# 64-channel cross attention by pairs of heads in row and column groups, keys in a ring of tiles, three banks for the projections in turn

**Profile.** The page is one execution under the profiler, slowest core; times in us unless marked ns, Lnnn a source line. Parts: engine busy times, 40 slices in busy tenths (PEclk is TensorE's granted clock), DMA queues, the critical chain, the costliest instruction groups (busy, mean ns, idle before and its releaser), DMA issues. The chain is left out here.

```text
span 2925.6 us, 44232 instructions
## 1 busy us (share of the span) xinstructions
PE 2419.8 (83%) x15232; PEld 1906.1 (65%) x15232; DVE 1556.0 (53%) x3417; ACT 1125.6 (38%) x3043; POOL 553.8 (19%) x786
## 2 busy tenths in 40 slices
PE   5799546669979985787978686979997899699997
PEld 3466322236756765787967333869996466499997
DVE  3566649963443443475556642445554456455555
ACT  4566245522322321352310122433432266455553
POOL 0200119961101103320033211000002322100000
PEclk8899779889989997898988887989997899699998
DMA  2000022210000003413400001422220000133331
GB/s 98 9 2 2 29 90 73 70 44 1 1 1 1 1 1 97 105 36 138 158 37 0 16 0 40 124 73 100 98 71 24 11 8 3 40 110 108 109 103 55
DMA packets 57455, 152.70 MB, mean 52 GB/s; under 512 B 16913, under 2 KB 31861, under 8 KB 55234
## 3 DMA queue, kind: packets, MB, share of 16 engines
q1 hardware_dynamic: 57286, 150.51, 16.3%
HBM read 139.00 MB, written 11.50 MB: 51 GB/s over the span
## 5 line engine op out<-in xcount | busy, mean ns | idle before, releaser
L1898 PE MATMUL ps<-l1a_zc,tables_sb 128*128 128x400 f32 x256 | 109.0, 558 | 96.5 <-POOL l1a_zc L1827 59.7
L1898 PEld LDWEIGHTS ps<-l1a_zc,tables_sb 128*128 128x128 f32 x256 | 47.3, 203 | 158.2 <-POOL l1a_zc L1827 88.2
L553 ACT ACTIVATE l1x_probs<-ps,l1x_nmax 100x361 f32<-100x361 f32 x128 | 72.0, 563 | 202.8 <-DVE l1x_nmax L641 202.8
L1838 POOL TENSOR_TENSOR l1a_dbx<-l1a_dx,l1a_rows 128x400 f32<-128x400 f32 x128 | 130.2, 1051 | 7.2 <-DMA l1a_rows<-l1a_rows_spilled 5.2
L2246 DVE TENSOR_TENSOR l3f_act_out<-l3f_act_out,l3f_gates 128x800 f32<-128x800 f32 x80 | 79.4, 993 | 82.4 <-ACT l3f_act_out L2202 82.4
L641 DVE TENSOR_REDUCE l1x_nmax<-ps 100x1 f32<-100x361 f32 x128 | 68.1, 532 | 94.3 <-PE ps L447 93.8
L2250 DVE TENSOR_TENSOR l3f_hg_low<-l3f_act_out,l3f_hg_high 128x800 fp32r<-128x800 f32 x80 | 79.5, 993 | 62.9 <-ACT l3f_hg_high L2208 62.9
L2090 PE MATMUL ps<-l3f_x_high,l3f_w_high 128*128 128x400 f32 x320 | 111.7, 349 | 0.0
L2089 PE MATMUL ps<-l3f_x_high,l3f_w_low 128*128 128x400 f32 x320 | 111.1, 347 | 0.3 <-DVE l3f_w_low L2180 0.3
L2091 PE MATMUL ps<-l3f_x_low,l3f_w_high 128*128 128x400 f32 x320 | 111.0, 347 | 0.0
L2090 PE MATMUL ps<-l3f_hg_high,l3f_w_high 128*128 128x400 f32 x320 | 110.2, 344 | 0.0
(11 more groups left out here) (643 smaller groups left out, 6728.4 us busy)
## 6 DMA issues: line engine op xcount, KB each, us to landing
l3f_landing<-l_ffn_units SPq DMA_DIRECT2D x40, 513.0 KB, 3.5
l3f_gates<-l3f_gates SPq DMA_DIRECT2D x40, 400.0 KB, 3.5
l2x_a_taps<-l2x_taps_spread SPq DMA_DIRECT2D x8, 1912.5 KB
l2f_landing<-l_ffn_units SPq DMA_DIRECT2D x17, 771.0 KB, 4.2
l1a_rows<-l1a_rows_spilled SPq DMA_DIRECT2D x32, 400.0 KB, 3.4
l1f_gates<-l1f_gates SPq DMA_DIRECT2D x16, 800.0 KB, 4.1
l1f_positions<-l1f_bd SPq DMA_DIRECT2D x16, 621.9 KB
l1f_landing<-l_ffn_units SPq DMA_DIRECT2D x16, 512.0 KB, 3.3
```

What stands on the lines that cost most here:

```text
L553: act.activation(probs[:, n % n_probs, i, 0:nk], scr, ACT.Exp, bias=nmax[:, j, h:h + 1], accum_out=rsum[:, j, h:h + 1]).then_inc(s.exp_don ...
L1838: pool.tensor_tensor(dbx[:, n % BUFS, :], dx[:, j, m, :], rows[:, g % RING, 0, :], ALU.mult).then_inc(s.dbx_ready, 1)
L1898: pe.matmul(y_bank(m), st.ident, zc[:, n % DONE, :], start=(i == 0), stop=(i == NS - 1)).then_inc(s.sum_done, 1)
```

**Timings so far.**

| what | value |
|---|---|
| median of 3 runs | 2917.1 us (2912.78 to 2928.72) |
| the profiled execution | 2927.39 us, its span 2925.6 us |
| TensorE matmul busy, whole span | 2419.8 us (83%) |
| VectorE / ScalarE / GpSimd busy | 1556.0 / 1125.6 / 553.8 us |
| granted TensorE clock, mean of the span | 0.899 |
| first and last scores of this stage | 675.4 us and 1078.3 us |
| 640 to 1100 us: TensorE / VectorE / ScalarE busy | 423.23 / 178.47 / 128.74 us of 460 |
| granted clock, 160 to 310 us (cross attention of layer 0) | 1.00 |
| granted clock, 870 to 885 us (between the two turns) | 0.56 |

**Reference program.**

```python
# B, S, D = 8, 100, 256; KEYS = 361; NUM_HEADS = 16; KEY_SIZE = VALUE_SIZE = 64
def _L1_xattn_ref(query, key, value, Wq, bq, Wk, bk, Wv, bv, Wo, bo):
    q = (query @ Wq + bq).reshape(b, s, NUM_HEADS, KEY_SIZE)
    k = (key @ Wk + bk).reshape(b, key.shape[1], NUM_HEADS, KEY_SIZE)
    v = (value @ Wv + bv).reshape(b, value.shape[1], NUM_HEADS, VALUE_SIZE)
    logits = jnp.einsum('bshd,bShd->bhsS', q, k) / np.sqrt(KEY_SIZE)
    weights = jax.nn.softmax(logits, axis=-1)
    attn = jnp.einsum('bhsS,bShd->bshd', weights, v).reshape(b, s, NUM_HEADS * VALUE_SIZE)
    return attn @ Wo + bo

x = _layernorm(x + _L1_xattn_ref(x, ctx_1024, ctx_1024, ...))
```

**Modification.** The stage gets a function of its own, `wide_heads`, and runs all 8 batches unrolled, with no loop and no barrier inside. It takes two heads per slot. Their scores are two matmuls on rows 0 to 63 and 64 to 127 of TensorE (`tile_position=(64 * i, 0)`), each with the queries of its own head, so the zero-padded copy is gone; they fill two banks, which the next pair uses again once both exponentials are done. The values are the weights of the second product now, two heads in columns 0 to 63 and 64 to 127 (`tile_position=(0, 64 * r)`), so the outputs come out with their channels on the partitions and aren't turned; they are multiplied by the inverse sums, which GpSimd widens and TensorE spreads over the partitions ("inv"). VectorE takes one maximum instruction for both heads and copies one turned tile, ScalarE the other. Keys are projected two slots ahead into a ring of four tiles, values by half batches, queries for two batches at once. All projections and other side work go through three banks in turn. The bias of v is carried through the output weights once, ahead of the first slot.

```diff
+def wide_heads(nc, st, name, w, bias):
+
+    H, HD, PAIRS, T = 16, 64, 8, 3
+    rows = [min(KROWS, KEYS - t * KROWS) for t in range(T)]
+    T_BANK, O_BANK, SIDE, SIDES = 2, 4, 5, 3
+    K_RING = 4
+    PER_HALF = PAIRS // 2
+    VW = PER_HALF * P
+    pairs = B * PAIRS
+    halves = 2 * B
+    items = {p: [[], [], []] for p in range(-3, pairs + 2 * PAIRS)}
+    for p in range(2, pairs):
+        items[p - 2][0].append(("k", p, 0))
+    for half in range(1, halves):
+        for t in range(T):
+            items[PER_HALF * half - 2 + t][1].append(("v", half, t))
+    for jj in range(1, B // 2):
+        for g in range(PER_HALF):
+            items[PAIRS * (2 * jj - 1) + 2 * g + 2][2].append(("q", jj, g))
+    for half in range(halves):
+        items[PER_HALF * (half + 1) + 2][1].append(("inv", half, 0))
+    for j in range(B):
+        items[PAIRS * (j + 1) + 4][2].append(("y", j, 0))
+        items[PAIRS * (j + 1) + 7][2].append(("turn_x", j, 0))
+    last_slot = max(p for p in items if any(items[p]))
+    front = [("k", 0, 0), ("q", 0, 0), ("k", 1, 0)] + [("v", 0, t) for t in range(T)] + [("q", 0, g) for g in range(1, PER_HALF)]
+    side_order = front + [x for p in range(last_slot + 1) for part in items[p] for x in part]
+    place = {x: c for c, x in enumerate(side_order)}
+    side_bank = lambda x: SIDE + place[x] % SIDES
...
+        norm = all_batches(nc, ctx, st, f"{name}_heads")
+        qT = sb("qT", [P, PAIRS, 2, S])
+        kT = sb("kT", [P, K_RING, KEYS])
+        vals = sb("vals", [KROWS, 2, T, VW])
+        probs = sb("probs", [S, 2, 2, T * KROWS])
+        probsT = sb("probsT", [KROWS, 2, 2, T * S])
+        nmax = sb("nmax", [S, 2, 2])
+        rsum, rinv = sb("rsum", [S, 2, H]), sb("rinv", [S, 2, H])
+        rinv_wide = sb("rinv_wide", [S, 2, VW])
+        o_sb, o_norm = sb("o_sb", [P, 2, PER_HALF * S]), sb("o_norm", [P, 2, PAIRS * S])
+        bias_rows = sb("bias_rows", [S, D])
...
+        with stage_sems(nc, sems + NORM_SEMS) as s, nc.Block() as block:
+            x_b = lambda j: st.X[:, j, :]
+            pair_tile = st.ps[0:S, 0:2, 0:KEYS]
+            turned_tile = lambda i: st.ps[0:KROWS, T_BANK + i, 0:T * S]
+            o_tile = st.ps[:, O_BANK, 0:PER_HALF * S]
...
+            def _(pool):
+                pool.memset(probs[:], 0.0).then_inc(s.probs_set, 1)
+                pool.wait_ge(s.bias_ready, 1)
+                for j in range(B):
+                    pool.tensor_tensor(norm.resid[:, j, :], x_b(j), bias_rows[:], ALU.add).then_inc(s.x_biased, 1)
+                for half in range(halves):
+                    j, u = divmod(half, 2)
+                    pool.wait_ge(s.inv_ready, half + 1)
+                    if half >= 2:
+                        pool.wait_ge(s.inv_spread, half - 1)
+                    pool.tensor_copy(rinv_wide[:, u, :].rearrange("q (h d) -> q h d", d=HD),
+                                     rinv[:, j % 2, u * PAIRS:(u + 1) * PAIRS].unsqueeze(2).to_broadcast([S, PAIRS, HD])).then_inc(s.inv_widened, 1)
+                    if u == 0 and j > 0:
+                        rstd_pool(pool, norm, s, j - 1)
+                rstd_pool(pool, norm, s, B - 1)
...
+                    if kind == "q":
+                        for i in range(2):
+                            m = 2 * part + i
+                            for k in range(KT):
+                                last = pe.matmul(st.ps[:, bank, 2 * i * S:2 * (i + 1) * S], w.q[:, k, m * P:(m + 1) * P], st.XT[:, k, 2 * n:2 * n + 2, :],
+                                                 start=(k == 0), stop=(k == KT - 1))
+                        last.then_inc(s.q_ready, 1)
+                    elif kind == "k":
+                        j, m = divmod(n, PAIRS)
+                        for k in range(KT):
+                            last = pe.matmul(st.ps[:, bank, 0:KEYS], w.k[:, k, m * P:(m + 1) * P], st.ctxT[:, j, k, :], start=(k == 0), stop=(k == KT - 1))
+                        last.then_inc(s.k_ready, 1)
+                    elif kind == "v":
+                        j, u = divmod(n, 2)
+                        at = slice(part * KROWS, part * KROWS + rows[part])
+                        for k in range(KT):
+                            last = pe.matmul(st.ps[0:rows[part], bank, 0:VW], st.ctxT[:, j, k, at], w.v[:, k, u * VW:(u + 1) * VW], start=(k == 0), stop=(k == KT - 1))
+                        last.then_inc(s.v_ready, 1)
+                    elif kind == "inv":
+                        pe.wait_ge(s.inv_widened, n + 1)
+                        for i in range(PER_HALF):
+                            last = pe.matmul(st.ps[:, bank, i * S:(i + 1) * S], rinv_wide[:, n % 2, i * P:(i + 1) * P], st.ident[0:S, 0:S], start=True, stop=True)
+                        last.then_inc(s.inv_spread, 1)
+                    elif kind == "y":
+                        pe.wait_ge(s.o_ready, 2 * n + 2)
+                        for m in range(PAIRS):
+                            last = pe.matmul(st.ps[0:S, bank, 0:D], o_norm[:, n % 2, m * S:(m + 1) * S], w.o[:, m, :], start=(m == 0), stop=(m == PAIRS - 1))
+                        last.then_inc(s.y_ready, 1)
+                    else:
+                        pe.wait_ge(s.xnew_ready, n + 1)
+                        for k in range(KT):
+                            last = pe.transpose(st.ps[:, bank, k * S:(k + 1) * S], st.X[:, n, k * P:(k + 1) * P], st.ident[0:S, 0:S])
+                        last.then_inc(s.xnew_turned, 1)
+
+                def scores(p):
+                    j, m = divmod(p, PAIRS)
+                    pe.wait_ge(s.k_copied, p + 1)
+                    pe.wait_ge(s.q_copied, PER_HALF * (j // 2) + m // 2 + 1)
+                    if p == 0:
+                        pe.wait_ge(s.bias_ready, 1)
+                    else:
+                        pe.wait_ge(s.exp_done, p)
+                    for i in range(2):
+                        group = slice(HD * i, HD * (i + 1))
+                        last = pe.matmul(pair_tile[:, i, :], qT[group, m, j % 2, :], kT[group, p % K_RING, :], start=True, stop=True, tile_position=(HD * i, 0))
+                    last.then_inc(s.scores_ready, 1)
+
+                def turn(p):
+                    pe.wait_ge(s.exp_done, p + 1)
+                    for i in range(2):
+                        if p > 0:
+                            pe.wait_ge((s.even_copied, s.odd_copied)[i], p)
+                        for t in range(T):
+                            last = pe.transpose(turned_tile(i)[:, t * S:(t + 1) * S], probs[:, p % 2, i, t * KROWS:(t + 1) * KROWS], st.ident[0:S, 0:S])
+                        last.then_inc(s.turned, 1)
+
+                def values(p):
+                    half, i = divmod(p, PER_HALF)
+                    pe.wait_ge(s.even_copied, p + 1)
+                    pe.wait_ge(s.odd_copied, p + 1)
+                    if i == 0:
+                        pe.wait_ge(s.v_copied, T * (half + 1))
+                        if half > 0:
+                            pe.wait_ge(s.o_copied, half)
+                    for t in range(T):
+                        for r in range(2):
+                            last = pe.matmul(o_tile[HD * r:HD * (r + 1), i * S:(i + 1) * S], vals[0:rows[t], half % 2, t, i * P + r * HD:i * P + (r + 1) * HD],
+                                             probsT[0:rows[t], p % 2, r, t * S:(t + 1) * S], start=(t == 0), stop=(t == T - 1), tile_position=(0, HD * r))
+                    last.then_inc(s.values_done, 1)
+
+                for x in front[:1]:
+                    on_the_side(x)
+                for m in range(PAIRS):
+                    last = pe.matmul(st.ps[0:S, 0, 0:D], bias["v"][:, m:m + 1].to_broadcast([P, S]), w.o[:, m, :], start=(m == 0), stop=(m == PAIRS - 1))
+                last.then_inc(s.bias_made, 1)
+                for x in front[1:]:
+                    on_the_side(x)
+                for p in range(last_slot + 1):
+                    if p < pairs:
+                        scores(p)
+                    for x in items[p][0]:
+                        on_the_side(x)
+                    if 0 <= p - 1 < pairs:
+                        turn(p - 1)
+                    for x in items[p][1]:
+                        on_the_side(x)
+                    if 0 <= p - 2 < pairs:
+                        values(p - 2)
+                    for x in items[p][2]:
+                        on_the_side(x)
+
...
+                def exponentials(p):
+                    j, m = divmod(p, PAIRS)
+                    act.wait_ge(s.max_ready, p + 1)
+                    if p == 0:
+                        act.wait_ge(s.probs_set, 1)
+                    if p >= 2:
+                        act.wait_ge(s.turned, 2 * (p - 1))
+                    for i in range(2):
+                        if m == 0 and i == 0 and j >= 2:
+                            act.wait_ge(s.inv_ready, 2 * (j - 1))
```

(171 more changed lines are left out.)

**Effect.** The edit saved 2.3% of the run time.

The changed kernel takes 2854.36 us, the median of 4 runs (2849.64 to 2863.06), against 2918.1 us for the kernel before, now the median of 4 (2912.78 to 2928.72). The ratio is 0.9774, with a 95% interval of 0.9751 to 0.9796: faster by about 66 us at that ratio, 63.7 us by the medians. The forecast was 2844 us in a range of 2820 to 2872 us.

What follows compares the result with a forecast made beforehand. TensorE was taken to bound the stage. Savings of 28 + 26 + 22 + 5 less 12 us of costs gave 69 us, raised to 73 for better overlap: 2844 us from 2918.1, range 2820 to 2872 us.

Steps and rivals of the forecast that it cites:

- TensorE is the bound, so what leaves its stream leaves the time: In the first turn's steady part TensorE is busy 173.66 of 175 us, so work removed from its stream shortens the time.
- Row groups save 0.44 us a pair, 28 us: Scores of two heads in row groups: 0.78 us a pair in place of 1.22, 28 us over 64 pairs.
- Column groups save 0.4 us a pair, 26 us: Values of two heads in column groups: 0.6 us a pair in place of 1.0, 26 us in all.
- The hole between the turns, 22 us: Gap between the two turns goes: about 14 us of idling and 8 us of slow clock.
- The start, 5 us: At the stage's start, tiles no longer cleared and copied give 5 us.
- Costs of 12 us: Added in the stage: inverse sums' spread 4 us, bias row 4 us, waits in slots holding only a key projection 4 us.
- The 4 us for better overlap that raised the sum from 69 to 73: A bit better overlap than the priced terms was taken to make the 69 us sum 73 us.
- The way to a slower kernel: Scores' single bank pair: if other TensorE work didn't hide behind the exponentials, 64 slots of 7.6 us, 2980 us; slower: 0.03.

**Why the forecast was right, and where its terms were off.**

The main cause of the 66 us: TensorE bounds this stage before and after (353.79 of 355 us busy at granted clock 1.00 after, 173.66 of 175 before), and its stream got shorter: two heads of 64 channels share it side by side, the hole between the two turns of four batches is gone, and the first matmul starts earlier. A group of matmuls counts in this stream, and holds TensorE, from its start to the start of the next group. The length of the stage in the traces makes a ladder of single steps:

| step | stage, us | change |
|---|---|---|
| kernel before | 458.5 | |
| eight batches in one turn, no copies of tokens and context | 435.1 | -23.4 |
| two heads a slot, outputs with channels on partitions, leaner start; scores on all rows, the values' column groups overlapping in part | 428.5 | -6.6 |
| scores in row groups | 406.0 | -22.5 |
| values of two heads alternating between column groups, overlapping in full | 392.5 | -13.5 |

The forecast was 2844 us from a sum of 69 us raised to 73; measured were 2854.36 us and 66 us. Point by point:

**TensorE is the bound, so what leaves its stream leaves the time: right.** Added up group by group, TensorE's stream fell by 58 us between the stage's first matmul and its last group (the waits in it included) and by 7 us ahead of the first one, 65 of 66 us. The experiments bear it out: putting the scores back on full rows cost 22.4 us of stage, running the two heads' values one after the other 13.5 us, both at once 36.0 us.

**Row groups save 0.44 us a pair, 28 us: right in the scores, too large in the whole.** The scores went from 1.22 to 0.78 us a pair as forecast, and their share of the stream from 78.6 to 50.2 us. But the key projection that follows holds TensorE for 1.32 us, and for 1.21 us where the same kernel has its scores on full rows. That is 6 us over 64 pairs, and the forecast had put it down as unchanged. With the row groups alone undone the stage grew by 22.4 us. The Trainium skill, TensorE: Matmul & The Clock Gate, section "Part 3: Packing small matmuls", says that matmuls in different row groups run at once and gives 3.07 times for four tiles of 32 rows; the trace agrees on the first, and for two tiles of 64 rows it shows 1.30 us against 0.78, 1.7 times, or 2.51 against 2.10 us with the projection behind them counted.

**Column groups save 0.4 us a pair, 26 us: right, a little too large.** The values' share fell from 68.3 to 42.8 us; 2.2 of these 25.5 us came already with the single turn (66.1 us), so 23.3 us belong to this step. It is overlap, as forecast: the records of the two heads start within 0.01 us of each other, and a pair takes 0.66 us where one head alone held TensorE for 0.50. With the same matmuls in another order, one head's three and then the other's, the second head's records start 0.23 us after the first's, a pair holds TensorE for 0.89 us and the stage grew by 13.5 us. So the two still overlap in that order, and a head's records in the new form take no less time (0.48 us from first start to last, 0.41 before); that the form gives nothing is read from these records and not from a run without any overlap. The Trainium skill, TensorEngine Tiling (Array Packing), section "When to Use Tiling", names this form, the swap of the stationary and the streamed side with two column tiles where the streamed side has 64 columns; the trace agrees that the two together pay, 66.1 to 42.8 us of stream.

**The hole between the turns, 22 us: right.** With nothing changed but that all eight batches run in one unrolled turn, without the copies of tokens and context, the kernel before has a stage 23.4 us shorter, 0.6 of them at the start. The hole held waits of 9.4 us for the second turn's first matmul and 2.7 us for the last normalisation, and slow matmuls: the last output product of the turn lasted 5.63 us in place of 3.65 (granted clock 0.50 from 860 to 862 us), the first query projection of the next 6.7 us in place of 3.5 (0.64 from 878 to 885 us).

**The start, 5 us: 7 us.** The wait ahead of the first matmul was 11.0 us with tiles cleared and copied, 10.4 us with the copies gone, and 3.6 us when the tile of values wasn't cleared any more, which had kept GpSimd busy for 5.2 us.

**Costs of 12 us: the list was incomplete on both sides.** Spreading the inverse sums cost 16.4 us where the turns of the outputs had taken 9.0 to 9.9, so 7 us and not 4. The bias row cost 4.8 us, forecast 4. Waits for the score banks came to 1.2 us, forecast 4. Not in the forecast were 6 us in the key projections, about 2 us each in the value projections and the turns of the probabilities, and on the other side a gain: the projections of the queries for two batches at once stream 200 columns per weight load in place of 100 and took 23.8 us against 31.0 in one turn of the old form. Counted against the kernel before in one turn, what gave less or cost more than forecast comes to about 18 us, what gave more or cost less to about 15 us. That the 69 us came within 3 us of the measured 66 is in part luck.

**The 4 us for better overlap that raised the sum from 69 to 73: wrong.** No row stood behind them. The scores of two heads hold TensorE for 0.78 us here and did so in the cross attention of layer 0, from which the price was taken, and a pair's values came to 0.66 us where 0.6 was forecast. Without the 4 us the forecast would have been 2848 us.

**The way to a slower kernel, TensorE waiting through maximum and exponentials: it didn't come about.** From the scores' start to the next possible scores the chain takes 3.18 us (660.37 to 663.55), and it set the pace in two slots of 64, for 0.92 and 0.29 us. The shortest slot of the steady part is 3.48 us, and it grew by 0.22 us when a pair's values took 0.23 us longer: work, not the chain, sets even that one, if by 0.3 us only.

**What to carry to other kernels.**

Where TensorE is full at full clock, price each group of matmuls from start to start of the next, and count the next group in: a change can shorten one group and lengthen its neighbour. Two heads of 64 channels were worth splitting over row groups for the scores and over column groups for the values; the values' gain came in full only with the matmuls alternating between the groups in program order (0.66 against 0.89 us a pair). A single pair of score banks was enough, as the work from one pair's scores to the next, the scores included, took longer (3.48 us at the least) than the chain from scores through maximum and exponentials (3.18 us). And an experiment that reorders work undoes an overlap only as far as the trace shows it undone: read the starts of the single records before what is left of the gain is put down to something else.

**What was not expected of the hardware.**

- A key projection right behind scores in row groups holds TensorE for 1.32 us, behind scores on all rows for 1.21 us, with the same instructions. The cause was not tried.
- Six matmuls of 64 weight columns in two column groups take 0.66 us when they alternate and 0.89 us when the three of one group come first: the order in the program decides on 0.23 us. In the second order the other group's first record starts 0.23 us after the first one's, ahead of the last two records of the group that comes first in the program (0.39 and 0.48 us).
- The spread of the inverses, four float32 matmuls that stream 100 columns against weights of 128 columns, holds 0.97 us (760.31 to 761.28 us); the eight records come to 0.12 us each, as the 100-column query projections do (31.0 us for 256 records), while the 200-column ones come to 0.19 us (23.8 us for 128 records). Inside a run of such records one starts 0.11 us after the last with 100 columns and 0.17 us with 200: twice the columns cost about half as much again.
